# The second layer's norm and high/low split, moved block by block into the first layer's feed-forward loop

## What was changed

`norm_stage` and `split_stage` are no longer called for the second layer. In the feed-forward's loop over blocks 1 to 3, iteration j also norms and splits block j-1, whose `XT` is complete, and block 3 follows behind the loop. TensorE's mean and variance matmuls stand ahead of hidden groups 2 and 5, in the two PSUM banks that the weights' transform used. The high and low parts go over the old ones in `XH` and `XL`, which stay allocated for both layers. All low parts are now VectorE's; all scaling is GpSimd's, as before. The buffers for squares, root and reciprocal are single.

```diff
+        sq = st.sb("sq", [P, DC, BANK])
+        std, rstd = st.sb("std", [P, BANK]), st.sb("rstd", [P, BANK])
         gate, up, down, turn = bank[0:2], bank[2:4], bank[4:6], bank[6:8]
+        mean, var = turn
...
             def _(pe):
+                def mean_of(j):
+                    pe.wait_ge(added, (j + 1) * DC + 1)
+                    pe.wait_ge(centred, j + 1)
+                    for c in range(DC):
+                        mm = pe.matmul(mean[:, :], k.avg[:, :], k.XT[:, c, tok(j)], start=(c == 0), stop=(c == DC - 1))
+                    mm.then_inc(mean_ready, 1)
+
+                def var_of(j):
+                    pe.wait_ge(squared, j + 1)
+                    pe.wait_ge(std_ready, j + 1)
+                    for c in range(DC):
+                        mm = pe.matmul(var[:, :], k.avg[:, :], sq[:, c, :], start=(c == 0), stop=(c == DC - 1))
+                    mm.then_inc(var_ready, 1)
+
                 def block_of(j):
                     for f in range(L0_FC):
+                        if not isinstance(j, int):
+                            if f == 2:
+                                mean_of(j - 1)
+                            elif f == 5:
+                                var_of(j - 1)
...
                 block_of(0)
+                pe.wait_ge(wd_kept, L0_FC // 2)
                 with pe.Fori(1, NJ) as j:
                     block_of(j)
+                mean_of(NJ - 1)
+                var_of(NJ - 1)
...
             def _(act):
+                def square(j):
+                    act.wait_ge(centred, j + 2)
+                    act.wait_ge(var_ready, j + 1)
+                    act.activation(sq[:, :, :], k.XN[:, :, tok(j)], ACT.Square).then_inc(squared, 1)
+
+                def root(j):
+                    act.wait_ge(var_ready, j + 2)
+                    act.wait_ge(rstd_ready, j + 1)
+                    act.activation(std[:, :], var[:, :], ACT.Sqrt, bias=k.eps[:, 0:1]).then_inc(std_ready, 1)
+
+                def high_x(j):
+                    for c in range(DC):
+                        act.wait_ge(scaled, DC * j + c + 2)
+                        act.activation(k.XH[:, c, tok(j)], k.XN[:, c, tok(j)], ACT.Copy).then_inc(xhi_ready, 1)
+
                 def block_of(j):
                     for f in range(L0_FC):
+                        if not isinstance(j, int):
+                            if f == 4:
+                                square(j - 1)
+                            elif f == 7:
+                                root(j - 1)
                         act.wait_ge(gate_ready, j * L0_FC + f + 1)
...
                     keep_high(j, L0_FC - 1)
+                    if not isinstance(j, int):
+                        high_x(j - 1)
...
+                square(NJ - 1)
+                root(NJ - 1)
+                high_x(NJ - 1)
...
             def _(pool):
+                def scale(j):
+                    pool.wait_ge(rstd_ready, j + 2)
+                    for c in range(DC):
+                        pool.tensor_tensor(k.XN[:, c, tok(j)], k.XN[:, c, tok(j)], rstd[:, :], ALU.mult).then_inc(scaled, 1)
...
+                block_of(0)
+                with pool.Fori(1, NJ) as j:
+                    block_of(j)
+                    scale(j - 1)
+                scale(NJ - 1)
...
             def _(dve):
+                def centre(j):
+                    dve.wait_ge(mean_ready, j + 1)
+                    for c in range(DC):
+                        op = dve.tensor_tensor(k.XN[:, c, tok(j)], k.XT[:, c, tok(j)], mean[:, :], ALU.subtract)
+                    op.then_inc(centred, 1)
+
+                def invert(j):
+                    dve.wait_ge(std_ready, j + 2)
+                    dve.wait_ge(scaled, DC * j + 1)
+                    dve.reciprocal(rstd[:, :], std[:, :]).then_inc(rstd_ready, 1)
+
+                def low_x(j):
+                    for c in range(DC):
+                        dve.wait_ge(xhi_ready, DC * j + c + 1)
+                        dve.tensor_tensor(k.XL[:, c, tok(j)], k.XN[:, c, tok(j)], k.XH[:, c, tok(j)].bitcast(F32), ALU.subtract)
...
                 with dve.Fori(1, NJ) as j:
                     for f in range(L0_FC):
+                        if f == 3:
+                            centre(j - 1)
                         hidden(j, f)
+                    invert(j - 1)
                     add(j)
+                    low_x(j - 1)
+                centre(NJ - 1)
+                invert(NJ - 1)
+                low_x(NJ - 1)
...
             l0_layer(nc, k, a)
-        for i, (attn, ffn) in enumerate(LAYERS[1:], 1):
-            norm_stage(nc, k, f"n{i}", k.XT, k.XN)
-            with Stage(nc, f"x{i}") as sx:
-                if i in SPLIT_LAYERS:
-                    k.XH, k.XL = sx.sb("XH", [P, DC, T], F32R), sx.sb("XL", [P, DC, T], F32R)
-                    split_stage(nc, f"s{i}", k.XN, k.XH, k.XL)
-                attn(nc, k, a)
-                clear_semaphores(nc)
-                ffn(nc, k, a)
-                clear_semaphores(nc)
+            l1_attn(nc, k, a)
+            clear_semaphores(nc)
+            l1_ffn(nc, k, a)
+            clear_semaphores(nc)
+        norm_stage(nc, k, "n2", k.XT, k.XN)
+        l2_attn(nc, k, a)
+        clear_semaphores(nc)
+        l2_ffn(nc, k, a)
+        clear_semaphores(nc)
```

More of the change, by code:

```diff
@@ L160, in _ @@
                     op.then_inc(scaled, 1)
[L164 to L192, removed]
 def split_in_place(nc, name, x, hi, lo):
@@ L937, in l0_ffn, with tok @@
         gate_ready, up_ready, silu_ready, hid_ready = st.sem("gate_ready"), st.sem("up_ready"), st.sem("silu_ready"), st.sem("hid_ready")
+        mean_ready, centred, squared, var_ready, std_ready, rstd_ready, scaled, xhi_ready = (
+            st.sem(n) for n in ("mean_ready", "centred", "squared", "var_ready", "std_ready", "rstd_ready", "scaled", "xhi_ready"))
         down_ready, added, hhi_ready, hlo_ready = st.sem("down_ready"), st.sem("added"), st.sem("hhi_ready"), st.sem("hlo_ready")
+        def tok(j):
+            return ds(j * BANK, BANK)
         with nc.Block() as block:
@@ L960, in block_of @@
                         mm.then_inc(down_ready, 1)
+                pe.sem_inc(var_ready, 1)
                 pe.wait_ge(had_ready, 1)
@@ L1010, in _ @@
                 act.sem_inc(silu_ready, 2)
+                act.sem_inc(std_ready, 1)
                 block_of(0)
@@ L1013, in _, with block_of @@
                     block_of(j)
+                square(NJ - 1)
+                root(NJ - 1)
+                high_x(NJ - 1)
             @block.gpsimd
             def _(pool):
-                pool.sem_inc(hlo_ready, 2)
-                with pool.Fori(0, NJ) as j:
+                def block_of(j):
                     for f in range(L0_FC):
@@ L1021, in _ @@
                         pool.tensor_tensor(hid_lo[:, f, :], hid[:, f % 2, :], hid_hi[:, f, :].bitcast(F32), ALU.subtract).then_inc(hlo_ready, 1)
+                def scale(j):
+                    pool.wait_ge(rstd_ready, j + 2)
+                    for c in range(DC):
+                        pool.tensor_tensor(k.XN[:, c, tok(j)], k.XN[:, c, tok(j)], rstd[:, :], ALU.mult).then_inc(scaled, 1)
+                pool.sem_inc(hlo_ready, 2)
+                pool.sem_inc(scaled, 1)
+                block_of(0)
[3 more added lines that the diff above has]
+                scale(NJ - 1)
             @block.vector
@@ L1072, in _ @@
                 dve.sem_inc(hid_ready, 2)
+                dve.sem_inc(centred, 1)
+                dve.sem_inc(rstd_ready, 1)
                 dve.sem_inc(added, 1)
@@ L3072 @@
     pass
-SPLIT_LAYERS = (1,)
-LAYERS = [None, (l1_attn, l1_ffn), (l2_attn, l2_ffn)]
 def program(nc, a):
```

## The computation

```python
    xn = _layernorm(x, axis=-1)                    # (x - mean) / sqrt(var + 1e-5), over 256 features
    x = x + _L0_attn_ref(xn, ...) + _L0_ffn_ref(xn, ...)
    xn = _layernorm(x, axis=-1)                    # the norm in question
    x = x + _L1_attn_ref(xn, ...) + _L1_ffn_ref(xn, ...)
    xn = _layernorm(x, axis=-1)
    x = x + _L2_attn_ref(xn, ...) + _L2_ffn_ref(xn, ...)
```

## Where the time went without the edit

| | |
|---|---|
| time, median of 3 runs | 3695.55 us (3692.95 to 3698.3) |
| profiled execution: time, span | 3696.46 us, 3694.6 us |
| mean granted TensorE clock | 0.963 |
| TensorE matmuls (PE) busy | 3383.6 us, 92% |
| VectorE (DVE) busy | 2425.9 us, 66% |
| ScalarE (ACT) busy | 1566.6 us, 42% |
| GpSimd (POOL) busy | 1181.3 us, 32% |

### Its profile

How to read it: one execution, slowest core, us unless ns; L and a number is a source line. 1 busy time by engine, 2 the same in 40 slices (tenths; PEclk the granted TensorE clock), 3 DMA queues, 4 the chain that set the end, 5 groups by cost and what they waited for, 6 DMA issues and landing times. The chain is left out here.

```text
span 3694.6 us, 65160 instructions
## 1 busy us (share of the span) xinstructions
PE 3383.6 (92%) x21360; PEld 2611.6 (71%) x21360; DVE 2425.9 (66%) x4492; ACT 1566.6 (42%) x2872; POOL 1181.3 (32%) x854
## 2 busy tenths in 40 slices
PE   8999999999988999999985779999779998799997
PEld 6888888887666888888862445555368886488883
DVE  4666666666335656665655878887478887488873
ACT  4555555554324444444432236666233333333332
POOL 4011020200236666666643200000114444444444
PEclk9999999999999999999998879999879999899998
DMA  5000000010001000000000412221144442244431
GB/s 175 4 13 16 1 26 3 26 36 1 0 0 56 20 13 18 17 19 17 19 0 23 183 60 82 82 81 62 37 125 109 118 116 71 57 113 111 111 97 49
DMA packets 134113, 199.98 MB, mean 54 GB/s; under 512 B 23120, under 2 KB 78288, under 8 KB 133968
## 3 DMA queue, kind: packets, MB, share of 16 engines
q1 hardware_dynamic: 127888, 190.55, 16.7%
q0 software_dynamic: 6144, 8.39, 1.4%
HBM read 162.06 MB, written 36.57 MB: 54 GB/s over the span
## 5 line engine op out<-in xcount | busy, mean ns | idle before, releaser
L2137 DVE TENSOR_REDUCE l2h_half<-l2h_s 128x1 f32<-128x512 f32 x512 | 337.2, 685 | 47.9 <-PE l2h_s L2039 45.2
L791 DVE TENSOR_REDUCE l0h_negtop<-l0h_sc 128x1 f32<-128x128 f32 (+7 forms) x256 | 193.1, 754 | 190.0 <-PE l0h_sc L687 186.3
L2124 ACT ACTIVATE l2h_PT<-l2h_s 128x1024 f32<-128x1024 f32 x256 | 248.3, 1022 | 163.6 <-PE l2h_s L2049 163.5
L813 DVE TENSOR_TENSOR l0h_PTL<-l0h_tp,l0h_PTH 128x512 fp32r<-128x512 f32 (+3 forms) x384 | 200.7, 551 | 124.4 <-ACT l0h_PTH L869 121.6
L869 ACT ACTIVATE l0h_PTH<-l0h_tp 128x512 fp32r<-128x512 f32 (+3 forms) x384 | 175.4, 496 | 221.2 <-PE l0h_tp L698 221.1
L2039 PE MATMUL l2h_s<-l2h_K,l2h_Q 128*128 128x512 f32 x512 | 219.1, 466 | 22.8 <-DMA l2h_K<-l_split 20.0
L879 ACT ACTIVATE l0h_probs<-l0h_sc,l0h_negtop 128x128 f32<-128x128 f32 (+7 forms) x256 | 190.2, 743 | 116.6 <-DVE l0h_negtop L791 115.6
L159 POOL TENSOR_TENSOR XN<-XN,n_rstd 128x512 f32<-128x512 f32 x24 | 29.9, 1266 | 566.5 <-DVE n_rstd L140 566.5
L765 POOL TENSOR_TENSOR l0a_wq_lo<-l0a_wq,l0a_wq_hi 128x256 fp32r<-128x256 f32 x15 | 11.1, 737 | 611.3 <-ACT l0a_wq_hi L853 611.3
L713 PE MATMUL l0h_cx<-l0h_PTH,l0a_VH 128*128 128x256 f32 (+1 forms) x640 | 183.5, 287 | 17.0 <-DVE l0h_PTL L813 17.0
L698 PE MATMUL l0h_tp<-ident,l0h_probs 128*128 128x128 f32 x1152 | 177.7, 277 | 20.8 <-DVE l0h_PTL L813 20.8
(11 more groups left out here) (449 smaller groups left out, 9918.7 us busy)
## 6 DMA issues: line engine op xcount, KB each, us to landing
l3p_decb<-l_decays SPq DMA_DIRECT2D x128, 256.0 KB, 4.3
l3p_w<-L_w SPq DMA_DIRECT2D x34, 512.0 KB, 3.7
l2h_Q<-l_split SPq DMA_DIRECT2D x64, 256.0 KB
l2h_K<-l_split SPq DMA_DIRECT2D x64, 256.0 KB
l3p_prow<-l_decays SPq DMA_DIRECT2D x128, 128.0 KB, 3.1
l_split<-l2q_hi SPq DMA_DIRECT2D x16, 512.0 KB, 3.6
l_split<-l2q_lo SPq DMA_DIRECT2D x16, 512.0 KB, 3.8
l3p_wgu<-L_ffn_w_gate_up SPq DMA_DIRECT2D x32, 256.0 KB, 4.8
```

The source lines that it names most:

```text
L791: dve.reduce_max(negtop[:, i % 4:i % 4 + 1], sc[s % 2][:, 0:(t + 1) * P], AX_X, negate=True).then_inc(top_ready, 1)
L813: dve.tensor_tensor(PTL[part], tp[n % 2][:, 0:m * P].rearrange("p (m n) -> p m n", m=m), PTH[part].bitcast(F32), ALU.subtract).then_inc(pt ...
L2124: act.activation(PT[:, b, kb, :], s2[kb % 2][:, :], ACT.Exp, scale=L2_SCALE).then_inc(exped, 1)
L2137: dve.reduce_max(half[:, b, t, z:z + 1], bank(slot_of(i))[:, :], AX_X).then_inc(s1_read, 1)
```

## Timing with the edit

New time over old: 0.9971, so close to no change.

The changed kernel takes 3683.95 us (median of 6 runs, 3679.0 to 3684.86), the kernel before 3695.4 (median of 6, 3689.38 to 3698.3). The ratio is 0.9971, with a 95% interval of 0.9961 to 0.9981: by it 10.7 us less, between 7.0 and 14.4. Its profiled execution was the slowest of the six, 3684.86 us, with a span of 3683.1.

What follows compares the result with a forecast made beforehand. The prediction took TensorE to bound the feed-forward's loop, with the norm and split behind it serial and exposed. Adding 10.9 us and saving 18.5 gave -7.6 us, 3688.0 us, range 3684.0 to 3693.5.

Steps and rivals of the forecast that it cites:

- What was removed: Between feed-forward and second layer: 32.9 us of serial norm and split shrink to block 3's 14.4 us tail, saving 18.5 us.
- What was added on TensorE: Feed-forward loop: mean and variance matmuls of blocks 0 to 2 cost TensorE 3.6 us a block, 10.9 us in all.
- What was thought to hide: Feed-forward loop: table loads, root, reciprocal and other engines' work fit in gaps; slack 0.4 us, a few tenths per block allowed.
- The slower case of the prediction: Feed-forward loop: exposed table loads and reciprocal cost three iterations 2.6 + 3.35 us each, 17.8 in all; slower given 0.08.
- The sum: Whole kernel: 10.9 us added on TensorE less 18.5 us saved gives -7.6 us, 3688.0 us.
- The missing term: Everything behind the second layer's first weight load: the prediction has no term for it; its sum holds only 10.9 and 18.5 us.

## Afterwards

### Why the prediction was right, and what it left out

**The main cause.** The kernel became 10.7 us faster (7.0 to 14.4): 3683.95 us, where 3688.0 was forecast, so that the time came out at the lower edge of the stated range of 3684.0 to 3693.5. In the traces 7.5 us of it lie between the feed-forward's first block and the second layer's first weight load: 17.9 us of exposed norm and split fell away, and 10.4 us of matmuls came into a loop that TensorE bounds. About 4.5 us more came in the second layer's attention, whose code the change leaves alone: there a small operation of VectorE had four times waited for a product of GpSimd, and no longer did.

**What was removed, forecast 18.5 us: right, measured 17.9.** From the last addition to the next weight load it is 33.7 us before and 15.8 after, since only block 3's norm and split stay behind the loop. From the mean matmuls' start to the end of the reciprocal the chain took 11.1 us (1092.38 to 1103.45) and not 10.5. The variance matmuls took 2.51 us there instead of 1.98, as the granted clock fell during them: it was 1.00 in the loop and up to 1097 us, 0.69 from 1097 to 1100, and 0.50, the lower of its two levels, behind that. TensorE had been busy for 2.15 of the 4.7 us ahead of 1097. This differs between executions: in the trace of the changed kernel with 13 empty VectorE instructions the same matmuls took 1.98 us.

**What was added on TensorE, forecast 10.9 us: right, measured 10.4.** A block of the loop grew from 34.64 to 38.10 us, 3.46 for eight matmul instructions of 128x512 in float32, where the 3.67 us of eight others, read from the old norm stage, had given 3.6. With those matmuls left out of the loop and everything else kept, the block took 34.67 us and the whole kernel 19 us less than before.

**What was thought to hide: right.** Two table loads of 1.28 us, a root, a reciprocal of 3.34, centring, squares, scaling and the low parts found room in the loop. The reciprocal ended 0.59 us ahead of the addition that follows it, where 0.4 was forecast. The slower case of the prediction, 3705.8 us with table loads and reciprocal exposed, did not occur: with the matmuls taken out and the other engines' work kept, a block took 0.03 us more than before.

**The sum, -7.6 us against -7.5 in the traces where the change acts: right; for the whole kernel it missed a term.** From the first addition of block 0 to the second layer's first weight load the two traces took 145.1 and 137.6 us; three further traces of kernels with the same code in that stretch took 145.1 and 146.6 (as before) and 137.0 (as changed), so that the gain in this stretch lies between 7.5 and 9.6 us.

**The missing term, all that follows the first weight load.** The prediction took it as unchanged, and gave no reason. It was not: the second layer's attention fell from 776.8 to 772.3 us. In the kernel before, VectorE paused at two places of that stage's loop, so that its statistics for a norm within the attention came up to 0.3 us late; GpSimd's next product then started 0.01 to 0.06 us ahead of VectorE's next operation in four of 64 groups. This operation, the shift (128x4 elements), takes 0.16 us else; there it lasted until that product ended, 1.23 or 1.27 us. Holding GpSimd's product until the shift was done, in the kernel before, removed all long shifts though the pauses stayed, and the stage took 773.4 us. With 51 empty VectorE instructions ahead of the stage the pauses went as well, and it took 771.7 us with the norm and split stages still in place; that kernel ran at 0.9974 of the time before. Timed beside it, the changed kernel with 13 such instructions, also without long shifts, was 6.3 us faster still (3682.02 against 3688.34): near the 7.6 forecast, though the medians are of 6 and 11 runs that spread over 10.5 and 6.9 us. The Trainium skill, SBUF — State Buffer, in "SBUF: two separate sides", calls the port pair of VectorE and GpSimd an exclusive lock that whoever starts first holds for its whole instruction, and counts a VectorE operation with two SBUF inputs among those that need it when the GpSimd instruction reads SBUF. By that rule the shift, which reads two SBUF tensors, waits for the whole product; the trace agrees, as it ended 0.02 us behind it (1244.96 and 1244.94).

**What stays open.** Why VectorE pauses in the kernel before and not in the changed one is not shown. The place of its instructions matters, as the empty ones show, but bringing the place back in the changed kernel (13 empty instructions) brought no pause. The size of the effect in an average execution is open too: fixing the order gained 8.9 us in the timed runs and 3.4 in the trace's stage, the 51 empty instructions 9.6 and 5.1. So the split of the 10.7 us into 7.5 and 4.5 is that of two single traces, and not that of the medians. The 1.05 us ahead of the first addition, and 1.7 us lost again behind the second layer's attention, are of the size by which such parts differ between the single traces: the first addition came between 969.14 and 972.01 us, and from the attention's last key projection to the last stage's first transpose it was 1770.7 to 1779.9 us in all eight traces, in code that no kernel changed.

**How much each half brings.** With only the norm moved, 2.6 us were gained up to the first weight load; with only the split joined to the norm stage, 0.6; with both, 7.5. The halves need each other: within the norm stage VectorE is the bound and runs against GpSimd (low parts 2.29 us instead of 1.29 a pair, scalings 3.27 instead of 2.50), and with the norm in the loop a separate split stage still costs 4.9 us. In the loop VectorE and GpSimd have idle time for both. In the total times this is hidden: with only the norm moved the ratio was 0.997 and not the 0.9993 that 2.6 us make, because that kernel too was free of long shifts (771.7 us for the stage), and its median lies 2.3 us over the changed kernel's with intervals that overlap.

### What to carry to other kernels

A serial stage between two bound ones is worth moving into the bound loop when what it adds on the bounding engine is less than the exposed time that it had; price it by that engine's work alone (three blocks of 3.46 us here, 10.4 in all, against 17.9), then check the slack of the others at the end of an iteration. When a small change moves the total by a few tenths of a per cent, compare the traces stage by stage: in the traces 4.5 us here came from a stage that the change did not touch. Where a tiny VectorE operation and a long GpSimd one become ready together, make the short one go first by a semaphore: in the kernel before that alone gained 8.9 us (5.5 to 12.2).

### What was not expected of the hardware

An operation of 0.16 us took 1.23 to 1.27 when a GpSimd product of 1.27 us had started 0.01 to 0.06 us ahead of it. Four such cases cost the stage 3.4 to 5.1 us, the differences between 776.8 us and the two kernels with the norm stage and without long shifts (773.4 and 771.7). They arose where VectorE's statistics came 0.03 to 0.3 us late, at fixed places of a loop; with 51 empty instructions ahead of the loop the delays were gone.
